# A decoder layer with routed experts: where the weights' low halves are formed, and where the attention outputs are multiplied

### What is the reference?

```python
def layer(x, ctx, p):
    x = x + attention(layernorm(x), p)          # rope, causal softmax, 16 heads over 4 kv heads, output projection
    x = x + 0.6 * sigmoid((ctx @ Wi)[:, :, None] + (ctx @ Wj)[:, None, :] + b) + 0.4 * layernorm(x)
    h = layernorm(x)
    s = softmax(h @ gate.T); w, idx = top_k(s, 2); w = w / w.sum(-1)
    moe = sum over the 8 experts e of cw[:, e] * ((silu(g) * u) @ w2[e]),  g, u = split(h @ w1[e])
    shared = (silu(h @ sw1.T) * (h @ sw2.T)) @ sw3.T
    return x + moe + shared
```

### What was edited?

GpSimd no longer forms the low halves in a block at the end of a batch: one of 12 cuts comes behind each of 12 masks of the next batch's attention, for the shared expert and two routed ones. The other six routed experts go to VectorE in 18 pieces (12 before); the last three pieces are formed beside the first routed tiles, whose order is changed so that this expert's tiles start from the 16th step on. ScalarE, not SyncE, issues the loads of those pieces. Of the attention outputs of a batch, one stands in the projections of the next (two before), one behind them, and two are cut into six parts, each behind three units of row scores. ScalarE takes one scaling of the last batch's rows from VectorE, and the order of the routing steps and of the normalisations in the shared-expert stage is moved.

```diff
-LATE = [5, 8, 6, 7]
+LATE = [3, 4, 5, 8, 6, 7]
...
-BESIDE_OUT = (range(0), range(0, 3), range(3, 6), range(6, LEAD))
+BESIDE_OUT = [range(3 * i, 3 * i + 3) for i in range(6)] + [range(18, LEAD)]
...
-SCATTERED = (((0, 1), (2, 3), (4, 5), (6, 7)), ((8, 9), (10, 11, 12), (13, 14, 15)))
-EARLY_UNIT = {6: 1, 11: 7}
-LATE_UNIT = {5: 0, 6: 2, 7: 3, 8: 4, 9: 5, 10: 6, 11: 8, 12: 9, 13: 10, 14: 11}
+SCATTERED = (((0, 1, 2), (3, 4), (5, 6), (7,)), ((8, 9), (10, 11, 12), (13, 14, 15)))
+EARLY_UNIT = {4: 3, 5: 4}
+LATE_UNIT = {1: 1, 3: 2, 6: 5, 7: 6, 8: 7, 9: 8, 10: 9, 11: 10, 12: 11, 13: 12, 14: 13, 15: 14}
+LOADED_AT = {0: 3, 2: 4, 4: 5, 5: 6, 6: 7, 7: 8, 8: 9, 9: 10, 10: 11, 11: 12, 12: 13, 13: 14, 14: 15, 15: 16}
...
+SOURCE = {7: 8, 8: 7}
+LAST_FROM = 16
...
-            for u in range(3, n_units - 2):
-                load_piece(u)
...
-            for half in range(2):
-                for i in range(META_SEMS // 2):
-                    load_meta(half * (META_SEMS // 2) + i)
-                load_piece(n_units - 2 + half)
+            for i in range(META_SEMS):
+                load_meta(i)
...
+                    if has(b, -1) and 2 <= u < 2 + sum(LOW_CUTS):
+                        low_cut(b - 1, u - 2)
...
-            def low_part(s, h):
+            def low_cut(s, k):
+                h, i = (0, k) if k < LOW_CUTS[0] else (1, k - LOW_CUTS[0])
                 o, dst, n, _ = halves[h]
-                pool.wait_ge(wst_ok, s * 2 + (h + 1))
-                for at in range(0, n, n // LOW_CUTS[h]):
-                    ins = pool.tensor_tensor(w_cols(s * WN, dst + n + at, n // LOW_CUTS[h]),
-                                             stage[:, o + at:o + at + n // LOW_CUTS[h]],
-                                             w_cols(s * WN, dst + at, n // LOW_CUTS[h]), ALU.subtract)
-                ins.then_inc(wlo_ok, 1)
-                pool.wait_ge(wlo_ok, s * 2 + (h + 1))
-                load_half(s + 1, h)
+                w = n // LOW_CUTS[h]
+                if i == 0:
+                    pool.wait_ge(wst_ok, s * 2 + (h + 1))
+                ins = pool.tensor_tensor(w_cols(s * WN, dst + n + i * w, w), stage[:, o + i * w:o + (i + 1) * w],
+                                         w_cols(s * WN, dst + i * w, w), ALU.subtract)
+                if i == LOW_CUTS[h] - 1:
+                    ins.then_inc(wlo_ok, 1)
+                    pool.wait_ge(wlo_ok, s * 2 + (h + 1))
+                    load_half(s + 1, h)
...
-                for h in range(2):
-                    low_part(b, h)
...
-                add_shared(h)
-                low_part(B, h)
...
+            pool.wait_ge(ids_ok, 2)
+            added = -1
             for part, groups in enumerate(SCATTERED):
                 pool.wait_ge(route_ok, 2 * part + 2)
-                if part == 0:
-                    pool.wait_ge(ids_ok, 2)
                 for group in groups:
                     for t in group:
                         scatter(t, part)
+                    added += 1
+                    add_shared(added)
+                while part == 0 and added < 6:
                     added += 1
                     add_shared(added)
...
+            def split_h3(b):
                 for t in range(NT):
                     a.wait_ge(h3_ok, NT * b + t + 1)
                     a.activation(high_half(b, t), x3s[:, t, :], ACT.Copy).then_inc(hhi_ok, 1)
+            def combine_last(t):
+                a.wait_ge(ch_x2ln, 2 * B)
+                a.activation(xr_last[:, t, :], xr_last[:, t, :], ACT.Identity, bias=lnB[:, t:t + 1],
+                             scale=lnA[:, t:t + 1]).then_inc(aff_ok, 1)
...
+            def load_piece(u):
+                s, p = SOURCE.get(LATE[u // 3], LATE[u // 3]), u % 3
+                o, _, n, _, r = pieces[p]
+                src = w2[s] if p == 2 else w1[s, p * (D // 2):(p + 1) * (D // 2), :]
+                a.wait_ge(piece_lo, u - 2)
+                a.dma_start(stage[:, o:o + n].rearrange("p (k n) -> p k n", n=r),
+                            src.rearrange("(k p) n -> p k n", p=P)).then_inc(piece_in[p], 16)
...
                 else:
                     a.wait_ge(piece_in[p], u // 3 * 16)
                 if u == 0:
+                    a.wait_ge(pv_ok, QUADS * B)
...
@@ -1019,16 +1041,19 @@
                 if has(b, 1):
                     rope(b + 1)
                 copy_sj(b)
-                if not has(b, 1):
-                    form_h3(b - 1)
-                    pair_exps(0)
-                for half in range(2):
-                    high_part(b, half)
-                    scale_stage(b, half)
                 if has(b, 1):
+                    for half in range(2):
+                        high_part(b, half)
+                        scale_stage(b, half)
                     negmax(b + 1, 0)
                     if has(b, -1):
                         form_h3(b - 1)
+                        split_h3(b - 1)
+                else:
+                    high_piece(0)
+                    form_h3(b - 1)
+                    pair_exps(0)
+                    split_h3(b - 1)
...
+                if i in LOADED_AT and i >= 1:
+                    load_piece(LOADED_AT[i])
+                if i == 1:
+                    tanh_sums(B - 1)
+                if i == 4:
+                    split_h3(B - 1)
+                if i == 8:
+                    pair_exps(1)
+                if i in LATE_UNIT and i >= 2:
+                    high_piece(LATE_UNIT[i])
+                if i == 3:
+                    high_piece(EARLY_UNIT[i + 1])
...
-                    tanh_sums(B - 1)
+                    load_piece(LOADED_AT[i])
+                    high_piece(LATE_UNIT[i + 1])
                 if i == 1:
-                    high_part(B, 0)
-                if i == 2:
-                    scale_stage(B, 0)
-                    high_part(B, 1)
+                    for t in range(NT):
+                        combine_last(t)
                 if i == 3:
-                    scale_stage(B, 1)
                     form_h3(B - 1)
-                if i == 7:
-                    pair_exps(1)
-                if i in LATE_UNIT:
-                    high_piece(LATE_UNIT[i])
-                if i + 1 in EARLY_UNIT:
+                if i == 4:
                     high_piece(EARLY_UNIT[i + 1])
...
+                if static(i) and i == 0:
+                    load_piece(n_units - 1)
                 if not static(i) or i < RT:
                     gate_silu(i + TT, k)
+                if static(i) and 1 <= i <= 3:
+                    high_piece(n_units - 4 + i)
...
+                if not has(b, 1):
+                    v.wait_ge(aff_ok, t + 1)
+                else:
+                    ch.link(v.tensor_scalar(xr_of(b)[:, t, :], xr_of(b)[:, t, :], lnA[:, t:t + 1], lnB[:, t:t + 1], ALU.mult, ALU.add))
...
                 invert_sums(b, 3)
                 if has(b, -1):
                     ins = x3_stat(b - 1, 0)
-                for k in range(6):
-                    if has(b, 1):
+                if has(b, 1):
+                    for k in range(6):
                         rotate(b + 1, k)
-                        if k >= 3 and k < 5:
-                            add_output(b, k - 3)
-                    if has(b, -1) and k < 3:
-                        ins = x3_stat(b - 1, k + 1)
-                    if has(b, -1) and k == 3:
-                        x3_aggr(b - 1, ins)
-                if has(b, 1):
+                        if k == 3:
+                            add_output(b, 0)
+                        if has(b, -1) and k < 3:
+                            ins = x3_stat(b - 1, k + 1)
+                        if has(b, -1) and k == 3:
+                            x3_aggr(b - 1, ins)
+                    if has(b, -1):
+                        x3_post(b - 1)
                     values(b + 1)
-                context(b)
-                if has(b, -1):
-                    x3_post(b - 1)
-                if not has(b, 1):
-                    best_two(0)
-                if has(b, 1):
-                    add_output(b, 2)
-                    for part in range(3):
+                    context(b)
+                    add_output(b, 1)
+                    for part in range(7):
                         for i in BESIDE_OUT[part]:
                             row_maxima(b + 1, i)
+                        if part == 2:
+                            add_output(b, 2)
+                        if part == 5:
+                            add_output(b, 3)
+                else:
+                    for t in range(1, NT):
+                        ins = x3_stat(b - 1, t)
+                    x3_aggr(b - 1, ins)
+                    context(b)
+                    x3_post(b - 1)
+                    best_two(0)
+                    low_piece(0)
+                    add_output(b, 0)
+                    add_output(b, 1)
+                    for t in range(NT):
+                        low_rows(b - 1, t)
+                    weigh_pairs(0)
```

(135 more changed lines are left out.)

18 lines of the change are left out of this document (removed).

### What did one profiled run look like?

The page is one execution under the profiler, slowest core; times in us unless marked ns, Lnnn a source line. Parts: engine busy times, 40 slices in busy tenths (PEclk is TensorE's granted clock), DMA queues, the critical chain, the costliest instruction groups (busy, mean ns, idle before and its releaser), DMA issues.

```text
span 789.9 us, 13891 instructions
## 1 busy us (share of the span) xinstructions
PE 676.9 (86%) x4632; PEld 357.6 (45%) x4633; DVE 451.2 (57%) x987; ACT 319.7 (40%) x489; POOL 333.8 (42%) x427
## 2 busy tenths in 40 slices
PE   2779998798987989698887589859999999999993
PEld 2324444243442444333444345535555556566561
DVE  6887586788987989967877747622111111111110
ACT  3125734258244671456585435512222222222221
POOL 2023532335233451524634575842454445445332
PEclk9959999699995999969999789979999999999997
DMA  8223153402634034449137499889899888988833
GB/s 278 80 78 116 55 116 84 136 2 66 165 97 144 26 109 80 122 157 191 56 85 201 141 162 152 138 168 156 132 129 122 137 134 129 134 140 124 131 54 40
DMA packets 110435, 94.15 MB, mean 119 GB/s; under 512 B 70768, under 2 KB 85104, under 8 KB 110384
## 3 DMA queue, kind: packets, MB, share of 16 engines
q1 hardware_dynamic: 92080, 50.26, 30.5%
q0 software_dynamic: 17056, 42.25, 28.4%
q10 hardware_dynamic: 1248, 0.98, 0.5%
HBM read 43.31 MB, written 23.53 MB: 85 GB/s over the span
## 4 chain that ended last, share of the span: by engine, by line
PE 47%; DVE 22%; SPq 8%; ACT 7%; DMA 6%; issue 5%; POOL 4%; ACTq 1%; POOLq 0%; DVEq 0%
PE ps L1763 19%; PE ps L1784 11%; DVE W L1181 7%; PE ps L1655 5%; SPq L497 3%; PE ps L1632 3%; PE ps L1669 3%; SPq L503 3%; POOL metad L774 2%; PE ps L1774 2%; DMA arena<-arena 2%; DMA W<-arena 1%; DVE W L1187 1%; ACT W L841 1%; PE ps L1634 1%
## 5 line engine op out<-in xcount | busy, mean ns | idle before, releaser
L1763 PE MATMUL ps<-W,arena 128*128 (+1 forms) x1032 | 161.5, 313 | 1.7 <-issue 1.5
L1784 PE MATMUL ps<-W,arena 128*128 (+3 forms) x495 | 121.6, 392 | 14.4 <-DVE arena L1483 14.4
L1181 DVE TENSOR_REDUCE W<-ps 128x1 f32<-128x384 f32 (+3 forms) x176 | 106.8, 637 | 39.2 <-PE ps L1634 38.3
L1763 PEld LDWEIGHTS ps<-W,arena 128*128 128x128 f16 x1032 | 100.5, 97 | 53.4 <-issue 4.6
L1478 DVE SCALAR_TENSOR_TENSOR arena<-ps,arena 128x352 f32<-128x352 f32 x55 | 28.8, 524 | 130.4 <-ACT arena L1048 127.3
L697 POOL TENSOR_SCALAR_AFFINE_SELECT W<-W 128x256 f32<-128x256 f32 x128 | 55.7, 443 | 112.1 <-ACT W L923 111.0
L923 ACT ACTIVATE W<-ps 128x1024 f32<-128x1024 f32 (+3 forms) x128 | 83.1, 705 | 40.7 <-PE ps L1669 40.0
L1655 PE MATMUL ps<-W 128*32 128x128 f32 (+3 forms) x1024 | 85.8, 454 | 10.4 <-DVE arena L1195 6.1
L1632 PE MATMUL ps<-arena,W 96*128 96x128 f16 (+3 forms) x256 | 74.0, 352 | 17.3 <-DVE W L1181 9.3
L712 POOL TENSOR_TENSOR W<-stage,W 128x352 f16<-128x352 f32 (+1 forms) x60 | 50.5, 891 | 84.9 <-ACT stage L967 84.8
L1784 PEld LDWEIGHTS ps<-W,arena 128*128 128x128 f16 (+1 forms) x495 | 48.7, 100 | 69.8 <-DVE arena L1483 14.7
(11 more groups left out here) (170 smaller groups left out, 955.7 us busy)
## 6 DMA issues: line engine op xcount, KB each, us to landing
stage<-in_w POOLq DMA_DIRECT2D x6, 1408.0 KB, 7.1
W<-W SPq DMA_DIRECT2D x84, 64.0 KB, 2.0
W<-in_x SPq DMA_DIRECT2D x5, 1024.0 KB, 5.4
stage<-in_w POOLq DMA_DIRECT2D x6, 768.0 KB, 5.6
out<-arena SPq DMA_DIRECT2D x17, 256.0 KB, 2.0
stage<-in_w SPq DMA_DIRECT2D x6, 704.0 KB, 12.6
out<-arena POOLq DMA_DIRECT2D x16, 256.0 KB, 6.9
arena<-in_x SPq DMA_DIRECT2D x3, 1024.0 KB, 5.7
```

What stands on the lines that cost most here:

```text
L1181: v.tensor_reduce(m[:, g, t, h:h + n], ps[:, 7 - i % 2, 0:n * w].rearrange("p (h w) -> p h w", h=n), AX.X, ALU.max).then_inc(m_ok, 1)
L1763: ins = pe.matmul(ps[:, 1 + 2 * k + g, 0:FF], src[:, xpart + c, :], w_cols(off, part * W1N + c * 2 * FF + g * FF, FF), start=(n == 0), sto ...
L1784: ins = pe.matmul(ps[:, DN_BANK[k], :], left[0:r, k, c, :], w_cols(off, 2 * W1N + part * W2N + c * D, D, r), start=(n == 0), stop=(n == 8))
```

### How fast was the old version?

| | |
|---|---|
| time, median of 3 runs | 794.1 us (792.09 to 799.24) |
| the profiled execution's own time | 791.7 us |
| its span | 789.9 us |
| busy: TensorE (PE), VectorE (DVE), ScalarE (ACT), GpSimd (POOL) | 676.9, 451.2, 319.7, 333.8 us |
| span 408 to 523 us (most of the shared expert): PE, DVE busy | 93.5, 74.3 of 115 us |
| span 523 to 790 us (mostly routed tiles): PE busy | 244.1 of 267 us |
| low pieces on POOL (L712): 60, median 852 ns | 50.5 us |
| low pieces on VectorE (L1268): 12, median 1626 ns | |

### Faster or slower?

Slower: a run takes 0.74% more time than it did.

The kernel became slower, not faster. Over 20 runs its median was 803.6 us beside 796.0 us of the kernel before in the same measurement; the ratio is 1.0074, with a 95% interval of 1.0046 to 1.0102. Measured once more, unaltered, it was 803.0 us beside 792.6 us, a ratio of 1.0122 (1.0081 to 1.0163). I had forecast 758 us.

What follows compares the result with a forecast made beforehand. The prediction took TensorE to bound the kernel, losing time to waits for VectorE and half clock after them. Its terms summed as 22 - 4 + 14 + 4 = 36 us gained, giving 758 us, range 744 to 775 us.

Steps and rivals of the forecast that it cites:

- Loads issued from ScalarE only save a wait: Routed tiles: loads from ScalarE avoid its 9.77 us wait for a staged piece queued behind SyncE's table loads.
- The routed start gives 4 us: Routed tiles: without the wait for the staged piece, the gathered rows end last, so only 4 us are counted.
- The shared expert's stage gives 14 us: Shared-expert stage: removing GpSimd's blocks regains 19 us of wait and half clock, less 5 us for VectorE's longer list.
- The three batch boundaries give 22 us: Batch boundaries in attention: without GpSimd's block, each regains 4 us of idle time and 3.5 us of clock, 22 us.
- Single cuts delay masks by 4 us: Attention: 36 cuts behind masks at 0.88 us each, mostly where GpSimd waits anyway; 4 us charged for late masks.
- The rival: Attention and gated tiles: exposed cuts (32 us) and six VectorE pieces (10 us) end near 800 us; over 1% slower: 0.03.

### Why was the prediction wrong?

I forecast 758 us, a gain of 36 us; the kernel became slower by 0.7 to 1.2%.

The main cause of the slowdown: the change issues weight loads of 704 and 768 KB from ScalarE while SyncE transposes the last batch's rows by DMA, and the router's logits wait for these rows. TensorE waited 19.7 us there (14.9 us in the other profile of the change), 3.6 us before. With these three loads cut to an eighth of their bytes, all instructions and waits kept, the kernel took 0.9924 of the time before, and its span fell from 806.3 to 791.0 us; the same cut in the kernel before changed nothing (1.0006). A second collision of the same kind lies in the last batch's attention: stage loads of 1408 and 768 KB beside the 4 KB of row maxima that TensorE waits for. With both out of the way the kernel took 0.9841 (0.9763 to 0.9920). Together they cost 2.3% (0.9841 against 1.0074) to 2.8% (against 1.0122), and what is left of the change without them is a gain of about 1.6%, 13 us of the 36 forecast. That is by the ratio; the spans of the two profiled executions differ by only 6.4 us (789.9 and 783.5).

The prediction went through four terms and a rival.

**Loads issued from ScalarE only save a wait: wrong, and this decided the sign.** I took the move of the loads from SyncE's queue to ScalarE's as pure gain, since ScalarE had waited 9.77 us for a load queued behind the routing table, and put its cost at nothing without a reason. I never asked what SyncE's order had protected. In the kernel before, SyncE issued every late load from the fourth on behind the transposings. These are the four transposings and what follows on TensorE in the changed kernel:

```profile
461.79 0.36 PE L1747 MATMUL ps<-arena 128*128 128x16 f16 x8 [3.60 <-DMA arena<-arena]
472.75 0.38 PE L1747 MATMUL ps<-arena 128*128 128x16 f16 x8 [10.60 <-DMA arena<-arena]
478.14 0.38 PE L1747 MATMUL ps<-arena 128*128 128x16 f16 x8 [5.01 <-DMA arena<-arena]
479.01 0.39 PE L1747 MATMUL ps<-arena 128*128 128x16 f16 x8 [0.49 <-DMA arena<-arena]
```

Each group of logits waits for one transposing. From the issue of the first to the last logits it was 31.0 us (448.01 to 479.01) beside 16.8 us before (451.49 to 468.24). The Trainium skill, "DMA: Bandwidth & Descriptors", section "Queues, rings and completion order", says that each DMA engine goes round robin between the queues that have work for it, a packet at a time. The runs agree that another queue is no other engine: the transposings landed after 14.6 to 23.4 us beside full loads in ScalarE's queue, after 5.0 and 7.9 us beside thin ones, and after 3.2 us in the kernel before. In which order packets went no run shows.

**The routed start gives 4 us, because the late piece no longer holds it and the gathered rows then end last: the order was right, the 4 us did not come.** From the last logits to the first routed up it took 72.7 us before and 74.2 us after. In the kernel before, ScalarE's wait for the piece held TensorE up for 7.96 us a little earlier, and then TensorE went from the shared expert's last tile to the first routed up without waiting:

```profile
530.11 4.02 PE L1784 MATMUL ps<-W,arena 128*128 128x512 f16 x9 [7.96 <-DVE arena L1483]
```

In the changed kernel no piece is late (the last low half that the first routed tile needs was formed at 540.4 us), and TensorE stands still for the routing's own chain: choose experts, scatter 32 index lists on GpSimd, load the tables, gather, transpose (first profile; gather, transposing, first routed up):

```profile
544.00 1.68 POOL L791 DMA_INDIRECT arena<-h16d,arena  x1 [9.44 <-issue]
550.31 1.32 SPq L584 DMA_TRANSPOSE arena<-arena  x1
557.48 5.52 PE L1816 MATMUL ps<-W,arena 128*128 x24 [13.16 <-issue]
```

The profile names only "issue" for this wait; in the code it is for the gathered rows, whose transposing is issued 7 us before. I had taken the chain to be as long as before. It was not: from the last logits to the issue of the first transposing of gathered rows it took 59.5 us before (527.74 - 468.24; 63.1 in the kernel before with thinned loads) and 65.1 us after (544.10 - 479.01; 62.7 to 68.4 in the six profiles of the changed kernel and its versions). Between GpSimd's issue of the last scatter and SyncE's first table load, which waits for the scatters, 3.9 us (5.4) had become 9.2 us (6.4 to 9.4). With the old 59.5 us the routed stage could have begun about 4 us earlier, as forecast; this is an estimate: 59.5 plus the 9.1 us from that issue to the first routed up are 68.6 us, against 72.7 us. ScalarE's late loads are in flight there too, but no run thinned those, so the cause of the longer chain stays open. In the changed kernel the chain starts at the last logits and ends in a wait of TensorE, so each microsecond by which the logits come late is paid at the end: with the three loads thinned the logits came 15 us sooner and the span was 15.3 us shorter.

The granted clock is also lower behind this wait: 0.69 in the first routed tile, which took 8.4 us to the next one (553.18 to 561.56), beside 5.9 us at 1.00 before (540.96 to 546.83). That is 2.5 of the 4.2 us by which the routed stage got longer; the rest stays open.

**The shared expert's stage gives 14 us, since GpSimd's block no longer stretches VectorE's small operations: mis-sized, about 4.** Of the 19 us that I had counted before the deductions only the wait of 8.18 us stood in a row. The block is gone, and with it this wait. But from the last context product to the issue of the transposings it was 59.0 us before (58.7 in the kernel before with thinned loads) and 55.2 us after (54.9 to 57.7 in the versions of the change). VectorE was ready for the normalisation at 433.2 us, 11.6 us sooner than before; ScalarE, which carries it out, now waits for something else:

```profile
439.11 2.92 ACT L897 ACTIVATE arena<-arena,W 128x512 f32<-128x512 f32 x4 [6.61 <-DMA out<-arena]
```

It overwrites rows in place and so waits 6.61 us for their store. The end of the longest wait had been the only thing I looked at, not the next one behind it. With the three loads thinned, the last logits came 71.2 us behind the last context product, beside 75.7 and 74.0 us in the two profiles of the kernel before.

**The three batch boundaries give 22 us, 4 us of idle time and 3.5 us of clock each: mechanism right, size wrong, about 4.** The 3.61 us operation took 0.17 us, and the wait and the half clock behind it were gone. With GpSimd's cuts put into a block again the operation took 3.97 us, TensorE waited 3.60 us, and its clock was 0.76 from 238 to 252 us. The Trainium skill, "SBUF — State Buffer", section "SBUF: two separate sides", has VectorE (with two SBUF inputs, or in a mode that uses two ports) and GpSimd share one pair of ports that the first one to start keeps for its whole instruction. The traces agree that the two shut each other out. They do not show that order: VectorE's operation began at 236.71 us, before GpSimd's at 236.77 us, and still lasted until all four of GpSimd's were done, not one. But from the first to the third context product, across two of these boundaries, it took 188.9 us instead of 192.4, or on average of the profiles 187.7 us (five of the change with single cuts) beside 191.0 (two of the kernel before). The third gave about 1 us, which the spread hardly tells from nothing: 72.8 and 73.0 us without the load collision, beside 74.4 and 73.2 us. TensorE's waits between the first and third context product show why, first before, then after:

```profile
PE ps L1622 <- DVE W L1181: 7.3, 2, 4.0
PE ps L1632 <- DVE W L1181: 5.3, 15, 0.8
```

```profile
PE ps L1666 <- DVE W L1216: 8.0, 16, 0.8
PE ps L1622 <- DVE arena L1185: 5.5, 2, 2.7
PE ps L1689 <- DVE arena L1230: 3.8, 4, 1.3
```

7.3 us of long waits are gone (the first of these lines), and at least as much came back in others: the three lines of the changed kernel are 2.7, 5.5 and 1.3 us more than the same waits before. One is new: an attention output used to fill TensorE while VectorE rotated the last queries; the change moved it, and TensorE waits 2.7 us there in each batch. From 190 to 318 us, a stretch with one boundary, TensorE's busy time fell from 113.3 to 109.8 us, the 3.5 us that I had priced for the clock, but its idle time rose by as much. VectorE is busy for 110 to 111 of these 128 us in both kernels, so what fits is that TensorE at full clock mostly arrives earlier at its next wait for VectorE; no run tested that alone. The clock also gave back less than it seemed: over the stretch its mean rose only from 0.935 to 0.960, since it is below 1.00 in other places now (0.86 from 223 to 238 us, where it was 1.00). I had priced half clock as if TensorE alone set the pace. (The price itself was rough: 9.78 us at half clock are 4.9 us by the ratio of the clocks, not the 6 us that I wrote; beside the miss this is small.)

**Single cuts delay masks by 4 us: too dear, under 1 us where it was counted.** TensorE's waits for masks went from 2.5 to 3.0 us in the same two batches.

**The rival**, that cuts behind masks and VectorE's six added pieces make it slower (near 800 us), came close to the measured time by luck: the waits for masks rose by 0.5 us, and with the cuts in a block again the kernel was no faster (1.0108). What made it slower was in no sentence of the prediction.

What stays open: how much of each collision a version with all its bytes could avoid. The loads were thinned, not moved, in the shared expert's stage, so no run shows a complete kernel at 0.984. Only the collision in attention was taken away with nothing left out, by issuing the two stage loads later, and then the ratio was 1.0011 (0.9962 to 1.0060). The plain remedy, ScalarE issuing the three loads behind the four transposings, was not run.

### What carries over to other kernels?

Before a load is moved to another engine's queue, list what the old queue's order kept it behind, and which small transfer in flight at the new place has an engine waiting for it. Price a removed wait by the next wait behind it, and a gain in clock by whether another engine sets the pace. Find the serial chain that ends the stage (in the changed kernel from the last logits to the first routed product, 73 to 76 us in every version) and count only what moves its start or shortens it; a chain that waited for nothing in the old profile may have grown when it comes to be the last.

### What was new about the hardware?

Four DMA transposings beside two loads of 704 KB landed after a median of 23.4 us in one profile, and the loads after 22.1 us; thinned to 88 KB the loads landed after 4.0 us and the transposings after 5.0 us. Over all profiles the transposings took 14.6 to 23.4 us beside full loads, 5.0 and 7.9 us beside thin ones, and 3.2 us with none. Issuing also got slow: SyncE's queue was at the four transposings for 25.96 us instead of 7.39 us, though the loads were in another queue, and for 8.88 and 7.41 us beside thin loads. A load of 4 KB held TensorE for 9.12 us with 1408 and 768 KB in flight beside it, in the execution of 812.1 us; in the other profiles with these loads it was at most 3.7 us.

VectorE's operation on 16 numbers a row took 3.61 and 3.97 us beside four GpSimd instructions of 3.51 us together, and 0.17 us without them: it ended only when all four had.
